# Attention scores from packed heads: 126 rows of one half, or 50 rows in each half of the partitions

**Trace summary.** The page is one execution under the profiler, slowest core; times in us unless marked ns, Lnnn a source line. Parts: engine busy times, 40 slices in busy tenths (PEclk is TensorE's granted clock), DMA queues, the critical chain, the costliest instruction groups (busy, mean ns, idle before and its releaser), DMA issues.

```text
span 763.2 us, 17588 instructions
## 1 busy us (share of the span) xinstructions
PE 682.5 (89%) x5438; PEld 584.8 (77%) x5439; DVE 435.4 (57%) x933; ACT 339.4 (44%) x698; POOL 298.1 (39%) x346
## 2 busy tenths in 40 slices
PE   0776799899898999999887999999999999999994
PEld 0455577677777777777655888888888899999994
DVE  6767876677676777777651444444444444444442
ACT  5342265556565656566555332333223333333341
POOL 8000233424353534333221064636900045555555
PEclk9688699999999999999999999999999999999998
DMA  8584277978787787878631544333211134444442
GB/s 268 166 234 112 63 184 178 239 178 224 187 216 194 185 213 177 218 183 205 154 85 57 166 138 137 137 126 128 68 49 55 35 122 148 144 155 151 146 133 83
DMA packets 83777, 115.29 MB, mean 151 GB/s; under 512 B 9152, under 2 KB 74816, under 8 KB 80672
## 3 DMA queue, kind: packets, MB, share of 16 engines
q1 hardware_dynamic: 76752, 92.97, 45.6%
q0 software_dynamic: 6992, 21.90, 8.9%
HBM read 74.72 MB, written 39.58 MB: 150 GB/s over the span
## 4 chain that ended last, share of the span: by engine, by line
PE 60%; DMA 20%; DVE 6%; SPq 5%; issue 4%; ACT 2%; POOL 2%; POOLq 0%; DVEq 0%; ACTq 0%
PE ps L1381 22%; DMA KP<-qk_d 20%; PE ps L1408 11%; PE ps L1140 7%; PE ps L1472 5%; PE ps L1235 4%; PE ps L1207 4%; PE ps L1224 4%; PE ps L1187 2%; DVE mx L970 1%; SPq L363 1%; SPq L364 1%; SPq L372 1%; SPq L362 1%; PE ps L1194 1%
## 5 line engine op out<-in xcount | busy, mean ns | idle before, releaser
L970 DVE TENSOR_REDUCE mx<-ps 128x2 f32<-128x512 f32 x256 | 167.1, 681 | 68.9 <-PE ps L1207 68.4
L1207 PE MATMUL ps<-KP,QP 126*128 126x256 f32 x512 | 109.2, 299 | 31.0 <-DMA KP<-qk_d 25.3
L1224 PE MATMUL ps<-QP,KP 128*128 128x256 f32 x512 | 114.4, 307 | 2.4 <-ACT late L722 1.4
L1207 PEld LDWEIGHTS ps<-KP,QP 126*128 126x128 f32 x512 | 82.4, 200 | 38.2 <-issue 19.6
L1381 PE MATMUL ps<-WHI,xTf 128*128 x312 | 100.7, 404 | 0.9 <-ACT xTf L759 0.6
L722 ACT ACTIVATE late<-ps 128x512 f32<-128x512 f32 x128 | 76.6, 599 | 50.2 <-PE ps L1224 50.0
L722 ACT ACTIVATE PT<-ps 128x512 f32<-128x512 f32 x128 | 73.6, 599 | 56.3 <-PE ps L1224 56.1
L1224 PEld LDWEIGHTS ps<-QP,KP 128*128 128x128 f32 x512 | 80.0, 194 | 18.5 <-issue 14.6
L575 POOL TENSOR_TENSOR sst<-sst,xa 128x256 f32<-128x256 f32 x32 | 23.5, 734 | 176.2 <-DVE sst L989 176.0
L1408 PE MATMUL ps<-xT,SHI 128*128 128x256 f32 x512 | 87.8, 283 | 0.9 <-ACT xT L780 0.8
L1408 PEld LDWEIGHTS ps<-xT,SHI 128*128 128x128 f32 x512 | 72.9, 192 | 1.3 <-issue 1.0
(11 more groups left out here) (165 smaller groups left out, 1292.6 us busy)
## 6 DMA issues: line engine op xcount, KB each, us to landing
qk_d<-stag SPq DMA_DIRECT2D x32, 512.0 KB, 6.1
QP<-qk_d SPq DMA_DIRECT2D x32, 256.0 KB, 4.0
KP<-qk_d SPq DMA_DIRECT2D x32, 256.0 KB, 5.8
WRAW<-in_wgu POOLq DMA_DIRECT2D x16, 512.0 KB, 5.1
xin<-xs_d SPq DMA_DIRECT2D x39, 128.0 KB, 2.0
ys_d<-yb SPq DMA_DIRECT2D x39, 128.0 KB, 1.7
x_all<-in_x SPq DMA_DIRECT2D x4, 1024.0 KB, 9.8
xn_d<-xnr SPq DMA_DIRECT2D x8, 512.0 KB, 2.9
```

The costliest lines, as they stand in the source:

```text
L970: v.reduce_max(mx[:, w % 2, 2 * hp:2 * hp + 2, j], SA[c % 3], AX.X).then_inc(s_reduced, 1)
L1207: ins = mmul(SA[c % 3][:, h, :], QP[s][0:MROW, col + j * P:col + (j + 1) * P], KP[s][0:MROW, col:col + N], start=True, stop=True)
L1224: ins = mmul(ps[:, ST + c % 2, h * N:(h + 1) * N], KP[s][:, col + kt * P:col + (kt + 1) * P], QP[s][:, col:col + N], start=True, stop=True)
```

**Timings so far.**

| what | before |
|---|---|
| median of three runs | 765.83 us (764.88 to 767.64) |
| the profiled execution | 764.97 us, span 763.2 us |
| mean granted clock of TensorE | 0.967 |
| TensorE matmul busy, whole span | 682.5 us (89%) |
| VectorE, ScalarE busy, whole span | 435.4 us (57%), 339.4 us (44%) |
| chain that ended last, whole span | PE 60%, DMA 20%, DVE 6%, SyncE queue 5% |
| stretch 200 to 300 us: TensorE, VectorE, ScalarE busy | 93.83, 72.65, 60.96 us |
| the same stretch: share of the DMA engines, rate | 0.78, 200 GB/s |

**Reference program.**

```python
xn = layernorm(x)                                   # x: (16, 256, 256)
q, k, v = (xn @ W + b for W, b in ...)              # split into 16 heads of 16
att = softmax(q . k / 4, over the keys)             # per sequence and head, 256 x 256
s = att . v + xn
g = silu(shared_expert(xn) + routed_expert(xn))     # top 1 of 8
out = x + s * g
```

**Modification.** Each unit's eight heads are split over the two halves of the partitions: four heads lie in partitions 0 to 49, four in partitions 64 to 113, and `QP` and `KP` are half as wide. A score product reads 48 or 50 rows, of one half, and is placed at rows 0 or 64 of the array. Products of `scores_t` and `scores` alternate one by one, and so do the halves; a step's eight pairs stand in four blocks of two. Packing a unit takes eight transfers of half the size (each row in two runs of 2 KB in place of one of 8 KB), and writing the maxima four in place of two. The zeroing of `QP` by ScalarE is gone. In the SyncE queue a step packs before it writes the maxima. TensorE takes the second pair of products before the transpose of the maxima, and ScalarE and VectorE have their order moved to match.

```diff
-UW = UH * N
+UW = UH // 2 * N
-MROW = P - 2
+HALF = P // 2
+MROW = 3 * DH
...
-                def part(a, l0, l1):
-                    return qk_d[bass.ds(u, 1), a, l0:l1, :, :].rearrange("u l (d h) t -> (u l d) (h t)", h=UH)
-                sp.dma_start(QP[s][0:2 * DH, :].bitcast(F32), part(0, 0, 2)).then_inc(packed[s], 16)
-                sp.dma_start(QP[s][2 * DH:3 * DH, :].bitcast(F32), part(0, 0, 1)).then_inc(packed[s], 16)
-                sp.dma_start(KP[s][0:DH, :].bitcast(F32), part(1, 0, 1)).then_inc(packed[s], 16)
-                sp.dma_start(KP[s][DH:3 * DH, :].bitcast(F32), part(1, 0, 2)).then_inc(packed[s], 16)
+                def part(a, l0, l1, half):
+                    return qk_d[bass.ds(u, 1), a, l0:l1, :, :].rearrange("u l (d g b e) t -> (u l d) g b (e t)",
+                                                                        g=2, b=2, e=2)[:, :, half, :]
+
+                def place(t, half, r0, r1):
+                    return t[s][HALF * half + r0:HALF * half + r1, :].rearrange("p (g c) -> p g c", g=2).bitcast(F32)
+                for half in range(2):
+                    sp.dma_start(place(QP, half, 0, 2 * DH), part(0, 0, 2, half)).then_inc(packed[s], 16)
+                    sp.dma_start(place(QP, half, 2 * DH, 3 * DH), part(0, 0, 1, half)).then_inc(packed[s], 16)
+                    sp.dma_start(place(KP, half, 0, DH), part(1, 0, 1, half)).then_inc(packed[s], 16)
+                    sp.dma_start(place(KP, half, DH, 3 * DH), part(1, 0, 2, half)).then_inc(packed[s], 16)
...
+                if exists(i, w, 3):
+                    pack(i, w + 3)
                 if exists(i, w, 1):
                     max_rows(i, w + 1)
-                if exists(i, w, 3):
-                    pack(i, w + 3)
...
-            act.wait_ge(zero_set, 1)
-            for w in range(RING):
-                a_.activation(QP[w][:, :].rearrange("p (h c) -> p h c", c=D),
-                              zero[:, :].rearrange("p (o c) -> p o c", o=1).to_broadcast([P, UW // D, D]),
-                              ACT.Copy).then_inc(qp_set, 1)
...
             def scores_t(i, w, c):
...
-                gr, kt, hp = c // 4, c // 2 % 2, c % 2
+                gr, kt, half = c // 4, c // 2 % 2, c % 2
...
-                for h in range(2):
-                    col = (4 * gr + 2 * hp + h) * N
-                    ins = mmul(ps[:, ST + c % 2, h * N:(h + 1) * N], KP[s][:, col + kt * P:col + (kt + 1) * P],
-                               QP[s][:, col:col + N], start=True, stop=True)
-                ins.then_inc(st_ready, 1)
+                rows = slice(HALF * half, HALF * half + MROW + 2)
+
+                def head(h):
+                    col = (2 * gr + h) * N
+                    return mmul(ps[:, ST + c % 2, h * N:(h + 1) * N], KP[s][rows, col + kt * P:col + (kt + 1) * P],
+                                QP[s][rows, col:col + N], start=True, stop=True, tile_position=(HALF * half, 0))
+                return head
+
+            def both(i, w, c):
+
+                here = scores_t(i, w, c)
+                if exists(i, w, 2):
+                    ahead = scores(i, w + 2, c)
+                    here(0)
+                    ahead(0)
+                    here(1).then_inc(st_ready, 1)
+                    ahead(1).then_inc(s_ready, 1)
+                else:
+                    here(0)
+                    here(1).then_inc(st_ready, 1)
...
-                scores_t(i, w, 0)
-                ahead(0)
+                both(i, w, 0)
+                both(i, w, 1)
                 if exists(i, w, 1):
                     if not first:
                         wait(pe, normed, count(i, w, 1, -1))
                     max_t(i, w + 1)
-                scores_t(i, w, 1)
-                ahead(1)
                 if not first:
                     weighted(i, w - 1, 1)
-                scores_t(i, w, 2)
-                ahead(2)
-                scores_t(i, w, 3)
-                ahead(3)
+                both(i, w, 2)
+                both(i, w, 3)
```

More of the change, by code:

```diff
@@ L212, in build @@
                                                           sem("exp_max"), sem("routed"))
-        pads_set, qp_set = sem("pads_set"), sem("qp_set")
+        pads_set = sem("pads_set")
         xst_in, xa_in = [sem(f"xst_in{p}") for p in range(2)], [sem(f"xa_in{p}") for p in range(2)]
@@ L370, in max_rows @@
                 sp.wait_ge(m_lo, count(i, w, 1, 1))
-                for l in range(2):
-                    sp.dma_start(QP[s][MROW + l:MROW + l + 1, :].bitcast(F32).rearrange("o (r q) -> o r q", q=P),
-                                 mm[:, l, :].bitcast(F32)).then_inc(m_in[s], 16)
+                for half in range(2):
+                    for l in range(2):
+                        row = HALF * half + MROW + l
+                        sp.dma_start(QP[s][row:row + 1, :].bitcast(F32).rearrange("o (r q) -> o r q", q=P),
+                                     mm[8 * half:8 * half + 8, l, :].bitcast(F32)).then_inc(m_in[s], 16)
             store_xn(0)
@@ L386, in _ @@
             sp.wait_ge(pads_set, RING)
-            sp.wait_ge(qp_set, RING)
             store_qk(0, 0)
@@ L586, in body @@
                         s, use = slot_use(i, 1)
-                        pool.wait_ge(m_in[s], use * 32)
+                        pool.wait_ge(m_in[s], use * 64)
                         load_half(i, i, half_in)
@@ L686, in max_hi @@
                     s, use = slot_use(i, w - 1) if w % RING else (RING - 1, i + w // RING)
-                    act.wait_ge(m_in[s], use * 32)
+                    act.wait_ge(m_in[s], use * 64)
                 a_.mul(mm[:, 0, :], ps[0:16, TRN, 0:P], -1.0).then_inc(m_hi, 1)
-            act.wait_ge(zero_set, 1)
-            for w in range(RING):
-                a_.activation(QP[w][:, :].rearrange("p (h c) -> p h c", c=D),
-                              zero[:, :].rearrange("p (o c) -> p o c", o=1).to_broadcast([P, UW // D, D]),
-                              ACT.Copy).then_inc(qp_set, 1)
             roots(0)
@@ L732, in step @@
                 exps(i, w, 0)
+                exps(i, w, 1)
                 if exists(i, w, 1):
                     max_hi(i, w + 1)
-                exps(i, w, 1)
                 if not first and exists(i, w, AHEAD - 1):
@@ L743, in step @@
                     xt_copy(i * 2 + (w // 2 + 3), (w // 2 + 1) % 2)
-                for c in range(4, 7):
-                    exps(i, w, c)
+                exps(i, w, 4)
+                exps(i, w, 5)
                 o_copy(i, w, 0)
+                exps(i, w, 6)
                 exps(i, w, 7)
@@ L967, in reduce_chunk @@
             def reduce_chunk(i, w, c):
-                j, hp = c // 4, c % 4
+                j, pair = c // 4, c % 4 ^ 1
+                at_h = pair % 2 * 4 + pair // 2 * 2
                 dve.wait_ge(s_ready, count(i, w, SC, c + 1))
-                v.reduce_max(mx[:, w % 2, 2 * hp:2 * hp + 2, j], SA[c % 3], AX.X).then_inc(s_reduced, 1)
+                v.reduce_max(mx[:, w % 2, at_h:at_h + 2, j], SA[c % 3], AX.X).then_inc(s_reduced, 1)
             def max_lo(i, w):
@@ L1043, in step @@
                 ahead(0)
+                ahead(1)
                 if exists(i, w, 1):
                     max_lo(i, w + 1)
-                ahead(1)
                 if not first and exists(i, w, AHEAD - 1):
@@ L1200, in scores, with scores_alone @@
                 s, use = slot_use(i, w)
-                j, hp = c // 4, c % 4
+                j, pair = c // 4, c % 4 ^ 1
+                half, g = pair % 2, pair // 2
                 if c == 0:
-                    pe.wait_ge(packed[s], use * 64)
+                    pe.wait_ge(packed[s], use * 128)
                 wait(pe, s_reduced, count(i, w, SC, (-1, 0, -2)[c] if c < 3 else c - 2))
-                for h in range(2):
[L1206 to L1209, removed]
+                rows = slice(HALF * half, HALF * half + MROW)
+                def head(h):
+                    col = (2 * g + h) * N
+                    return mmul(SA[c % 3][:, h, :], QP[s][rows, col + j * P:col + (j + 1) * P],
+                                KP[s][rows, col:col + N], start=True, stop=True, tile_position=(HALF * half, 0))
+                return head
+            def scores_alone(i, w, c):
+                head = scores(i, w, c)
+                head(0)
+                head(1).then_inc(s_ready, 1)
             def max_t(i, w):
@@ L1217, in scores_t, with head @@
                 s, use = slot_use(i, w)
-                gr, kt, hp = c // 4, c // 2 % 2, c % 2
+                gr, kt, half = c // 4, c // 2 % 2, c % 2
                 if c == 0:
-                    pe.wait_ge(m_in[s], use * 32)
+                    pe.wait_ge(m_in[s], use * 64)
                 wait(pe, exp_done, count(i, w, 8, c - 1))
-                for h in range(2):
-                    col = (4 * gr + 2 * hp + h) * N
-                    ins = mmul(ps[:, ST + c % 2, h * N:(h + 1) * N], KP[s][:, col + kt * P:col + (kt + 1) * P],
```

(25 more changed lines are left out.)

**Estimate beforehand.** Bound: a circle through packing K in attention, with no engine full. Gains of 1.21 + 0.6 = 1.8 us, less about 0.4 us, leave 1.4 us over 28 units: 39 us off 766, forecast 727 us (703 to 760).

**Effect.** New time over old: 1.0631, so slower.

The changed kernel takes 811.65 us (median of 4 runs, 810.29 to 814.98) against 765.85 us before: a ratio of 1.0631, 95% interval 1.0587 to 1.0675. It is 46 us slower. Ratios and their intervals are estimates over the fast runs, not quotients of two medians (here 1.0598).

A forecast was written before the change was run, and what follows sets the result against it.

The forecast's parts named there:

- about 0.4 us for twice as many packing transfers: SyncE queue, attention stage: the only cost set against the gain, about 0.4 us a unit for doubled packing transfers.
- its gain of 1.8 us a unit: Attention stage: 1.21 us of waiting for packed K removed plus 0.6 us of quicker score products on TensorE.
- The slower way that the prediction named: SyncE queue becomes its own circle through store, packing and maxima: 10.4 us a unit and more, about 775 us; slower 0.11.
- 0.33 us an issue: SyncE queue: length taken for each of thirteen issues a unit, from their 2.5% to 3.1% shares of the chain.
- Its 6.1 us to the store's landing: SyncE queue: time until a unit's store lands, added to thirteen issues to make 10.4 us and more.
- The reason for putting that way aside: SyncE queue: the store was held to land sooner once the packing before it has drained; no size given.
- the old circle: Attention stage before: packed K, first score product, transpose of maxima, next packing; two K transfers start 10.07 us apart.
- the 0.6 us a unit: TensorE score products: gain counted from array halves side by side, where fully side by side would give 1.92 us.
- the predicted 1.21 us a unit: TensorE: each unit's first score product waits 1.21 us for packed K; packing ahead of the maxima removes it.

**Why the prediction was wrong.**

The prediction was 727 us (703 to 760), faster; measured were 811.65 us against 765.85 us before. The main cause: for every unit (eight heads of half a sequence) the packing, which reads q and k back from DRAM, and the maxima go out through one queue, SyncE's. The change raised these from six issues to twelve and the price of a packing issue from about 0.37 us to about 0.59 us. Together, with the gaps between them, they went from 3.2 us to 8.6 us a unit. With the 0.4 us of the store's issue and the 3.0 us until the stored q and k have landed, for which the next packing waits, they make a circle of some 12 us a unit (12.23 us in the mean, against 10.67 us before). Doubling the issues alone, in the old kernel with its bytes, products and order, cost 41 us (803.73 us against 762.64 us); leaving out seven of the eight packing transfers of the changed kernel, their bytes with them, and keeping all its products, brought it to 733.98 us.

- The step that failed is the price of the queue: the prediction took only "about 0.4 us for twice as many packing transfers" off its gain of 1.8 us a unit. The added work of the queue measured 5.4 us a unit (8.6 less 3.2): 3.8 us of it for the packing (5.6 us against 1.8 us), and 1.6 us for the maxima (2.8 us against 1.15 us), whose two further transfers the sum left out. The sum charged the issues against TensorE's path, as if the queue had time to spare, and did not set the queue's own work beside the length of a unit.
- The slower way that the prediction named, at 0.11, was the mechanism that came true: packing waits for its unit's store, and the store stands behind packing and maxima. It was mis-sized, at 10.4 us a unit and about 775 us. It took 0.33 us an issue from the shares of the chain, but a chain counts only the part of an issue that lay on it. The queue's timeline of the kernel before shows the two maxima at 1.15 us, 0.58 us each, and the packing issues at 0.32 to 0.40 us, and these rose with their new pattern. Measured were 8.6 us for the twelve issues and their gaps, where 0.33 us each give 4.0 us. Its 6.1 us to the store's landing were too many by 3.1 us, which hid part of the error.
- The reason for putting that way aside, that the store lands sooner once the packing has drained, was right (3.0 us against 6.1 us; with the maxima issued by GpSimd, so that the store stood right behind the packing, the queue waited for it up to 5.0 us) and too little: 3.1 us won against 5.4 us lost. And the store's landing had hardly been in the circle before: between 60 and 380 us the old queue waited for it once, 2.4 us.
- That the old circle ran through the landing of the packed K, and that packing ahead of the maxima would cut it, was right. The landing of K left the main chain, and putting the maxima ahead of the packing again made the changed kernel slower still, 867.1 us in one run.
- That TensorE would get quicker was right, and the 0.6 us a unit were too few. At the full granted clock a block of eight score products took 0.68 us (237.16 to 237.84) against 1.05 us (238.88 to 239.93) before, about 1.5 us a unit. It bought nothing in the changed kernel, since TensorE then stood and waited for the maxima (2.38 us in one unit, 42.8 us over the span).

A sentence of the Trainium skill bears on this. Its page "DMA: Bandwidth & Descriptors", section "Issuing engines are not separate DMA queues", says that issuing from several engines only saves the sequencer's time to start a transfer, "which is usually small relative to the DMA itself". For one transfer this case's trace has 0.57 us beside a landing of about 3 us, a fifth of it; but a queue issues its transfers one after another, and the eight of a unit take 5.6 us (231.84 to 237.46), longer than a landing. The page "Perfetto Trace Analysis", section "What "DMA-bound" means", lists as one kind of DMA-bound kernel the one whose issuing sequencer shows nothing but transfers; the changed kernel comes near to that kind in its attention stage (in the mean a wait of 1.6 us for the store in a unit of 12 us), with the DMA engines at a share of 0.60 from 200 to 300 us.

TensorE's granted clock fell as well, and that is a consequence. From 236.0 to 239.2 us of the changed kernel it was 1.00 (2.4 GHz); then TensorE waited 2.38 us for the maxima, and from 241.9 to 246.0 us it was 0.50 (1.2 GHz), where one group of weighted products took 1.94 us and not 1.07 us:

```profile
236.00:239.20 3.20, 3.20 (x35) 2.45 (x28) 2.66 (x7) 1.98 (x5) 1.41 (x2) 1.00 0.68 211
239.20:241.90 2.70, 0.33 (x3) 0.13 (x2) 0.04 (x1) 0.00 (x0) 0.00 (x0) 0.91 0.08 26
241.90:246.00 4.10, 4.10 (x31) 2.38 (x33) 2.37 (x5) 1.97 (x5) 1.33 (x2) 0.50 0.98 293
```

These are windows of the changed kernel: stretch, length, busy us and count of PE, PEld, VectorE, ScalarE and GpSimd, granted clock, share of the DMA engines, GB/s. With most packing left out the wait was gone, and the clock from 200 to 300 us was 1.00 instead of 0.86.

What stays open: why an issue of the new pattern costs 0.2 us more. It differs from the old one in two runs in a row and one more dimension, and no run took these apart. With transfers cut by columns, one run a row, the price stayed at 0.32 to 0.37 us. The other first partition of half of the transfers is not the reason: the four issues to the second half cost 0.56 us each, those to the first half, which begins where it did before, 0.56 to 0.69 us. How much of the 733.98 us is owed to the bytes that were left out is open, and so is what packing first would give in the kernel before (the predicted 1.21 us a unit), and what TensorE's gain is worth in time: no run changed these by themselves.

**What to carry to other kernels.**

Add up the work of the queue that issues the transfers as you would an engine's: issues a unit times the length of one, read from the queue's timeline and not from the chain's shares, and set it beside the length of the unit. A layout that splits tiles over the partitions multiplies transfers; here six issues of a queue became twelve, and their cost outweighed what the array gave. Where a queue stores a block and later reads it back, issue the store as early as its data allow, and do not put issues in front of it that are not needed sooner: moving the store ahead of four transfers took 26 us off here.

**What the runs showed of the hardware.**

- An issue's price did not fall with its bytes: 128 or 256 KB in one run a row cost the SyncE queue 0.32 to 0.40 us, 64 or 128 KB in one run a row 0.32 to 0.37 us, 64 or 128 KB in two runs a row 0.56 to 0.69 us; a row of maxima cost 0.58 us in 16 pieces (8 KB) and 0.64 us in 8 (4 KB).
- Four such rows of maxima cost GpSimd 2.0 to 2.1 us together, less than the SyncE queue's 2.8 us, but as time of the engine itself.
- Products placed on the two halves of the rows started at the same moment, 237.16 us each, and two of them took the time of one: behind the first pair of a block (0.22 us) starts came 0.12 us apart for the pair, where products on all rows started 0.12 us apart one by one.
- This did not need alternating halves: with four products in a row on one half and then four on the other, a block of eight still took 0.68 us, and products of the second half started ahead of two that stood before them in the program.
